# A recurrent block on eight cores: output product in two halves with the tokens added by VectorE, another order of the main attention, and weight chunks behind the first row

## The chip, the cores and the metric

The kernel runs on all eight cores of one Trainium2 chip, each on its own 512 tokens of 128 features. The time is the device time, in microseconds, of the slowest core. A core has TensorE (PE in the profile; its weight loads are PEld), VectorE (DVE), ScalarE (ACT), GpSimd (POOL) and SyncE (SP), which issues most of the DMAs. The engines run side by side and wait for one another through semaphores.

## The reference, cut to what matters

```python
xn = _layernorm(x, axis=-1)
s = attn(xn)     # one main head of width 256 (complex), softmax over 512 tokens, output product, bias
# ffn(xn):
x = _layernorm(src, ln1_g, ln1_b)                        # src is xn
q, k, v, p = ...                                         # 16 heads of width 8, positions by p
att = jax.nn.softmax((ac + bd) * scale, axis=-1)
attn_out = jnp.einsum('bhij,bjhd->bihd', att, v).reshape(Bs, Ss, Ds) @ wo
src = src + attn_out
x2 = _layernorm(src, ln2_g, ln2_b)
sel = jax.nn.sigmoid(x2 @ sel_w)
scores, idx = jax.lax.top_k(sel, K)                      # 4 of 32 experts
h = jax.nn.relu(jnp.einsum('bsd,edh->bseh', x2, keys))
moe_out = jnp.einsum('bseh,ehd,bse->bsd', h, values, gate)
g = silu(src + moe_out)
out = x0 + s * g                                         # x0: the input tokens
```

The first of the two attentions is called the main one here, the second the sixteen heads.

## The kernel before, in words

The order of every engine is written out by hand: each engine has one function, and semaphores tie them. The work comes in three stages.

**Front and heads.** Four quads of four heads (`NQ`), each in 16 ticks (`TICKS`). A tick is one score matmul pair of one head against 128 keys (L748, L749), with, for the next quad, rotations (L689) and guards (L704): a guard is a score whose row maxima (VectorE, L1088) are later subtracted. The maxima of a pair of heads are transposed (L715), copied by ScalarE (`rowmaxT`, L1337) and sent by SP into row 107 of `u_b` (L548, here a *row*). The scores of a pair, at ticks 0 and 8, wait for their row. Before the first quad there are 18 front steps, counted by m from -6 to 11. ScalarE takes the exponentials (L1404). SP also issues copies within a quad (L542), keys' rows from DRAM (L498 to L501), the copies of turned weights `own_weights(0)` and `own_weights(1)` (L510, four each; the second are for heads 8 to 15, first used in the later ticks of quad 0) and the weight chunks of the experts: 16 pieces of 128x512 (`chunk`, L491) into three places of `stage`. ScalarE rounds a chunk to its high part (L1350, `keys_hi`, `vals_hi`), GpSimd subtracts for the low part (L1527); VectorE does both for chunks 8, 10, 12 and 13. Chunks 0, 1, 2 are taken up by ScalarE in ticks 4, 8 and 11 of quad 0. ScalarE works strictly in order, so a chunk that is not there holds the exponential behind it.

**Between heads and experts.** The main attention: four key blocks, each a score (three matmuls, L866 to L868), a guard row added by a fourth (L872), an exponential (L1430) and an attend (eight matmuls recorded for four, L886). Two PSUM banks of `ps_turn` serve the four scores in turn, so score 2 waits for exponential 0. Beside it stands the path that leads on: the last heads' output is transposed (L770), scaled (L1126, L1128), transposed again (L896), copied by ScalarE to `attnT` (L1435) and multiplied with `wo` (L901) into one bank, `acc`, into which four matmuls with the unit matrix had put the tokens `xn` (L893). VectorE takes statistics from that bank (L1159, L1163, L1166), GpSimd the power (L1564), VectorE copies the sum to `src2` (L1167) and makes the normalised tokens `zn` (L1170), TensorE transposes them (L915), ScalarE makes `x2_hi` (L1441), VectorE `x2T` and `x2_lo` (L1173, L1175). With these the experts' hidden matmuls (L942, L943, L948) and the gate logits (L922) start. A first matmul of hidden slot 0 waits for `x2_hi`.

**Experts.** 32 hidden products; the gate is found by VectorE (L1179 to L1188), transposed (L974), copied by ScalarE (L1467), written to DRAM by SP (L593) and read back as rows over all partitions (L601). Ten experts take their gate row from a matmul (L955), the others from those copies (L1225). Then the products with the values (L965 to L968).

The lines that the change touches are in the kernel's tensor, vector, scalar and sync functions:

## Time and profile before

| | us |
|---|---|
| median of 3 runs | 166.49 |
| lowest and highest run | 165.99, 169.1 |
| the profiled execution | 167.47 |
| its span, slowest core (core 2) | 165.7 |
| spans of all cores | 162.7 to 165.7 |
| busy: TensorE, VectorE, ScalarE, GpSimd | 156.4, 119.2, 102.9, 101.1 |

The profiled execution's own time is 1.77 us longer than its span, since the span runs from the first to the last instruction. In a timeline a row gives start, length, engine, line, operation, output and inputs; the brackets at its end say how long the engine had stood idle before it and who released it. Several equal instructions in a row are one row, with their number. Matmuls are pipelined: the next starts before the length of the one before has passed.

### The profile page before, as it was taken

The page shows a single profiled execution, that of the slowest core. Times are in us where ns is not written, and L with a number is a line of the kernel's source. Part 1 is how long each engine was busy: PE and PEld are TensorE (multiplying, and loading weights), DVE is VectorE, ACT ScalarE, POOL GpSimd, SP SyncE. Part 2 cuts the span into 40 slices and gives each one's busy share as a digit, 9 for nine tenths or more (in the row PEclk, how much of TensorE's full clock was granted, in tenths as well). Part 3 has the DMA queues.
Part 4 walks back from the last instruction along what each step waited for, and adds up shares of the span by engine and source line. Part 5 has one row for each costly group of instructions (what it writes and reads, how often), then busy time and mean ns, then how long its engine had stood idle before and what let it go on. Part 6 is the DMA issues. An engine that isn't in the chain of part 4 may idle for free.

```text
span 165.7 us, 2465 instructions; the slowest of 8 cores (162.7 to 165.7 us)
## 1 busy us (share of the span) xinstructions
PE 156.4 (94%) x783; PEld 108.1 (65%) x783; DVE 119.2 (72%) x238; ACT 102.9 (62%) x196; POOL 101.1 (61%) x90
## 2 busy tenths in 40 slices
PE   6999998699999999999999999999998999999980
PEld 2447774576474756468465637888876888888970
DVE  4539999699596987979682872567467875699153
ACT  3086989598477895778585963536955391486021
POOL 5694767389878775699930330250059999997021
PEclk9999999999999999999999999999999999999999
DMA  5993451623230300313120244000048969000001
GB/s 115 261 277 126 126 163 47 105 75 91 64 103 17 115 0 6 112 25 95 64 91 1 74 122 129 0 0 4 18 96 333 358 246 319 40 4 0 0 0 65
DMA packets 7765, 16.10 MB, mean 97 GB/s; under 512 B 1156, under 2 KB 2632, under 8 KB 7752
## 3 DMA queue, kind: packets, MB, share of 16 engines
q1 hardware_dynamic: 7176, 14.76, 29.6%
q10 hardware_dynamic: 576, 1.18, 2.3%
q8 instruction: 6, 0.10, 0.2%
q14 instruction: 7, 0.06, 0.1%
HBM read 13.58 MB, written 0.85 MB: 87 GB/s over the span
## 4 chain that ended last, share of the span: by engine, by line
PE 85%; DMA 8%; DVE 2%; ACT 2%; issue 1%; POOL 1%; DVEq 0%
PE ps_acc L762 9%; PE ps_score L748 9%; PE ps_score L749 8%; PE ps_guard L704 5%; DMA k_b<-spill_gate 4%; PE ps_turn L704 4%; PE ps_acc L660 3%; PE ps_acc L968 3%; PE ps_acc L965 3%; PE ps_acc L966 3%; DMA u_b<-rowmaxT 2%; PE ps_turn L689 2%; PE ps_guard L886 2%; PE ps_turn L942 2%; PE ps_score L942 2%; PE ps_score L948 2%
## 5 line engine op out<-in xcount | busy, mean ns | idle before, releaser
L1088 DVE TENSOR_REDUCE rowmax<-ps_guard 128x1 f32<-128x512 f32 x34 | 22.8, 683 | 8.5 <-PE ps_guard L704 8.4
L1519 POOL TENSOR_TENSOR u_b<-rot_a,u_a 78x512 fp32r<-78x512 f32 x16 | 20.9, 1304 | 12.4 <-ACT u_a L1333 12.2
L748 PE MATMUL ps_score<-u_a,k_a 128*128 128x512 f32 x56 | 23.0, 411 | 2.0 <-DMA u_b<-rowmaxT 2.0
L1507 POOL TENSOR_TENSOR rot_a<-rot_a,rot_b 128x512 f32<-128x512 f32 x16 | 20.5, 1281 | 5.0 <-DVE rot_b L1084 4.8
L1572 POOL TENSOR_TENSOR u_b<-prob,u_a 128x512 fp32r<-128x512 f32 x12 | 15.2, 1295 | 12.1 <-ACT u_a L1458 12.1
L749 PE MATMUL ps_score<-u_b,k_b 107*128 107x512 f32 x56 | 22.1, 395 | 0.0
L1088 DVE TENSOR_REDUCE rowmax<-ps_turn 128x1 f32<-128x512 f32 x30 | 19.9, 683 | 1.2 <-PE ps_turn L704 1.1
L1404 ACT ACTIVATE prob<-ps_score 128x512 f32<-128x512 f32 x28 | 16.5, 597 | 6.3 <-PE ps_score L749 5.8
L1404 ACT ACTIVATE over_vals<-ps_score 128x512 f32<-128x512 f32 x24 | 14.0, 594 | 7.2 <-PE ps_score L749 7.2
L762 PE MATMUL ps_acc<-prob,vhead 128*32 128x512 f32 x64 | 16.5, 604 | 0.0
L748 PEld LDWEIGHTS ps_score<-u_a,k_a 128*128 128x128 f32 x56 | 10.5, 188 | 8.6 <-issue 4.5
L704 PE MATMUL ps_guard<-k_a,u_a 128*128 128x512 f32 x34 | 14.4, 433 | 0.3 <-ACT u_a L1333 0.3
L704 PE MATMUL ps_turn<-k_a,u_a 128*128 128x512 f32 x30 | 12.8, 426 | 0.0
L762 PE MATMUL ps_acc<-over_vals,vhead 128*32 128x512 f32 x48 | 12.6, 605 | 0.0
L749 PEld LDWEIGHTS ps_score<-u_b,k_b 107*128 107x128 f32 x56 | 10.6, 189 | 1.6
L1333 ACT ACTIVATE u_a<-rot_a 128x512 fp32r<-128x512 f32 x16 | 10.1, 630 | 2.3 <-POOL rot_a L1507 2.1
L1527 POOL TENSOR_TENSOR vals_lo<-stage,vals_hi 128x512 fp32r<-128x512 f32 x4 | 5.1, 1283 | 9.8 <-ACT vals_hi L1350 9.8
L704 PEld LDWEIGHTS ps_guard<-k_a,u_a 128*128 128x128 f32 x34 | 6.3, 188 | 7.1 <-issue 4.7
L1527 POOL TENSOR_TENSOR keys_lo<-stage,keys_hi 128x512 fp32r<-128x512 f32 x8 | 10.3, 1290 | 0.0
L1458 ACT ACTIVATE u_a<-prob 128x512 fp32r<-128x512 f32 x12 | 7.5, 630 | 4.3 <-DVE prob L1211 4.1
L968 PE MATMUL ps_acc<-u_b,vals_hi 128*128 128x512 f32 x24 | 9.5, 395 | 0.0
L966 PE MATMUL ps_acc<-u_a,vals_lo 128*128 128x512 f32 x24 | 9.4, 390 | 0.0
(268 smaller groups left out, 404.6 us busy)
## 6 DMA issues: line engine op xcount, KB each, us to landing
k_b<-spill_gate SPq DMA_DIRECT2D x6, 512.0 KB, 6.6
k_a<-spill_gate SPq DMA_DIRECT2D x5, 512.0 KB, 9.2
stage<-in_keys SPq DMA_DIRECT2D x8, 256.0 KB, 3.1
stage<-in_values SPq DMA_DIRECT2D x8, 256.0 KB, 2.9
u_b<-u_a SPq DMA_DIRECT2D x8, 112.0 KB
prob<-in_main SPq DMA_DIRECT2D x1, 643.0 KB, 10.2
tables_pack<-in_tables ACTq DMA_DIRECT2D x1, 512.0 KB, 10.3
spill_k<-u_b SPq DMA_DIRECT2D x2, 256.0 KB, 2.2
```

The source lines that it names most:

```text
L704: mm(o, u_a[:, slot(h), ib * P:(ib + 1) * P], k_a[:, slot(h), :], start=True, stop=True).then_inc(s["guard_ps"], 1)
L748: mm(o, k_a[:, slot(h), keys_at], u_a[:, slot(h), :], start=True, stop=False)
L749: mm(o, k_b[0:KB, slot(h), keys_at], u_b[0:KB, slot(h), :], start=False, stop=True)\
L762: i = mm(acc[32 * g:32 * g + 32, :], vhead[:, jb, c:c + 32], prob_of(q, jb, g), start=jb == 0, stop=jb == T - 1)
L966: mm(acc, vals_lo[:, e, :], hi, start=False, stop=False)
L968: mm(acc, vals_hi[:, e, :], lo, start=False, stop=e == HELD - 1).then_inc(s["moe_done"], 1)
L1088: eng.tensor_reduce(rowmax[:, n // TICKS, n % TICKS:n % TICKS + 1], work["guard", n][0], X, ALU.max)\
L1404: eng.activation(prob_of(q, jb, g), score_bank(k)[0], ACT.Exp, scale=HEAD_SCALE)\
L1507: eng.tensor_tensor(rot_a[:, h % 2, :], rot_a[:, h % 2, :], rot_b[:, h % 2, :], ALU.add)\
L1519: eng.tensor_tensor(u_b[0:D, slot(h), :], rot_a[0:D, h % 2, :], u_a[0:D, slot(h), :].bitcast(F32), ALU.subtract).then_inc(s["u_lo_done"], 1)
L1527: eng.tensor_tensor(lo, stage[:, c % STAGE, :], hi.bitcast(F32), ALU.subtract).then_inc(s["chunk_lo"], 1)
L1572: eng.tensor_tensor(lo, hidden_of(e), hi.bitcast(F32), ALU.subtract).then_inc(s["hid_lo_done"], 1)
```

## The change

Five pieces.

- `own_weights(1)`, `chunk(0)`, `chunk(1)` and `chunk(2)` are issued later on SP: chunk 0 at front step 11 instead of 4, `own_weights(1)` in tick 0 of quad 0 instead of front step 6, chunks 1 and 2 in ticks 4 and 5 of quad 0 instead of front step 11.
- The matmuls with the unit matrix go. The output product is made in two halves of two token blocks, each into a bank of its own (`acc` and bank 0 of `ps_score`), and ScalarE copies `attnT` in two halves.
- VectorE adds `xn` to each half while it writes `src2` to SBUF. It takes the statistics and `zn` from `src2`. The copy of the sum goes. Half 0's statistics stand between the two additions.
- TensorE's order of main scores, guards and attends: score 1 and guard 1 come ahead of the transposes of the attention output, and the attends are later by one place each; attend 3 stands before the experts' first matmul instead of behind hidden slots 0 and 1.
- ScalarE takes exponential 1 ahead of `attnT`, and exponential 3 ahead of `x2_hi`.

SP's order around the first two rows, before. `u_b<-rowmaxT` is a row, `vals_hi<-turn_w` the turned weights, `stage<-in_keys` a chunk:

```order
L542 DMA u_b<-u_a 28x1024
L491 DMA stage<-in_keys 128x512
L510 DMA vals_hi<-turn_w 32x2x256 x4
L548 DMA u_b<-rowmaxT 1x8x128
L542 DMA u_b<-u_a 28x1024
L498 DMA k_a<-spill_k 8x4x512
L500 DMA k_b<-spill_k 8x4x512
L501 DMA k_b<-spill_k 8x4x512
L491 DMA stage<-in_keys 128x512 x2
L548 DMA u_b<-rowmaxT 1x8x128
```

The same place of the changed kernel:

```order
L543 DMA u_b<-u_a 28x1024
L549 DMA u_b<-rowmaxT 1x8x128
L543 DMA u_b<-u_a 28x1024
L499 DMA k_a<-spill_k 8x4x512
L501 DMA k_b<-spill_k 8x4x512
L502 DMA k_b<-spill_k 8x4x512
L492 DMA stage<-in_keys 128x512
L511 DMA vals_hi<-turn_w 32x2x256 x4
L549 DMA u_b<-rowmaxT 1x8x128
L492 DMA stage<-in_keys 128x512 x2
```

One chunk and four copies have moved from ahead of the first row to between the keys' rows and the second row, and two chunks from ahead of the second row to behind it.

TensorE behind the last heads, before, from the transposes of the last heads' output (L770) to the first attend (L886):

```order
L770 MATMUL ps_acc<-first_pack,oT 128x128 x4
L893 MATMUL ps_acc<-xn,first_pack 128x128 x4
L896 MATMUL ps_acc<-first_pack,attn 128x128 x4
L866 MATMUL ps_turn<-turn_w 128x512
L867 MATMUL ps_turn<-turn_w,turn_q 128x512
L868 MATMUL ps_turn<-turn_q,turn_w 128x512
L901 MATMUL ps_acc<-late_pack,rot_b 128x128 x4
L872 MATMUL ps_turn<-turn_q,ones_all 128x512
L886 MATMUL ps_guard<-vmain,prob 128x129 x4
```

And now:

```order
L770 MATMUL ps_acc<-first_pack,oT 128x128 x4
L866 MATMUL ps_turn<-turn_w 128x512
L867 MATMUL ps_turn<-turn_w,turn_q 128x512
L868 MATMUL ps_turn<-turn_q,turn_w 128x512
L872 MATMUL ps_turn<-turn_q,ones_all 128x512
L896 MATMUL ps_acc<-first_pack,attn 128x128 x4
L866 MATMUL ps_turn<-turn_w 128x512
L867 MATMUL ps_turn<-turn_w,turn_q 128x512
L868 MATMUL ps_turn<-turn_q,turn_w 128x512
L903 MATMUL ps_acc<-late_pack,rot_b 128x128 x2
L903 MATMUL ps_score<-late_pack,rot_b 128x128 x2
L872 MATMUL ps_turn<-turn_q,ones_all 128x512
```

A whole score with its guard has moved between the two transposes, where the unit matmuls stood, and the product writes two banks.

TensorE at the experts' start, before, from the transposes of `zn` (L915) to hidden slot 2, the first into `ps_turn`:

```order
L915 MATMUL ps_acc<-first_pack,zn 128x128 x4
L886 MATMUL ps_guard<-vmain,prob 128x129 x4
L942 MATMUL ps_score<-k_a,keys_hi 128x512
L943 MATMUL ps_score<-k_a,keys_lo 128x512
L942 MATMUL ps_score<-k_a,keys_hi 128x512
L943 MATMUL ps_score<-k_a,keys_lo 128x512
L922 MATMUL ps_acc<-late_pack,xfT 128x32 x4
L948 MATMUL ps_score<-k_b,keys_hi 128x512 x2
L886 MATMUL ps_guard<-vmain,prob 128x129 x4
L942 MATMUL ps_turn<-k_a,keys_hi 128x512
```

And now:

```order
L916 MATMUL ps_acc<-first_pack,zn 128x128 x4
L886 MATMUL ps_guard<-vmain,prob 128x129 x4
L943 MATMUL ps_score<-k_a,keys_hi 128x512
L944 MATMUL ps_score<-k_a,keys_lo 128x512
L943 MATMUL ps_score<-k_a,keys_hi 128x512
L944 MATMUL ps_score<-k_a,keys_lo 128x512
L923 MATMUL ps_acc<-late_pack,xfT 128x32 x4
L949 MATMUL ps_score<-k_b,keys_hi 128x512 x2
L943 MATMUL ps_turn<-k_a,keys_hi 128x512
```

The attend behind the transposes is now the last one; the attend behind the low products is gone from there.

The diff:

```diff
--- before.py
+++ after.py
@@ -251,6 +251,7 @@
         moe_bank = [(ps_turn, ps_score)[t // 2][:, t % 2, 0:P] for t in range(T)]
         early_tokens, late_tokens = slice(T // 2 * P, S), slice(0, T // 2 * P)
         early_acc = ps_guard[:, 0, early_tokens]
+        wo_bank = (acc, ps_score[:, 0, :])
 
         names = ("no_score x_in first_in x_in2 front_in turn_in back_in tables_in key_a_in key_b_in main_in late_in half_set memset_done "
                  "stats_done mv_done var_ready rstd_ready zn_ready xn_ready zT_ps xfT_ready k_ps k_hi_done k_lo_done "
@@ -264,7 +265,7 @@
                  "chunk_hi chunk_lo chunk_hi_v chunk_lo_v pick_done xn_rstd bias_done main_hi_done main_lo_done mg_ps "
                  "mmax_done mrow_done mmaxT_ps mmaxT_done mainrow_in mscore_ps "
                  "mexp_done mpv_done rmain_done main_done "
-                 "attnT_ps attnT_ready wo_ps bstats bmv bvar brstd z2_ready z2T_ps x2T_ready x2_hi_done "
+                 "attnT_ps attnT_ready wo_ps src2_done bvar brstd z2_ready z2T_ps x2T_ready x2_hi_done "
                  "x2_lo_done logit_ps esel_done dve_chain gate_ready gateT_ps gateT_hi gateT_done hid_ps "
                  "relu_done gsel_ps stored_gated fused_gated hid_hi_done hid_lo_done held_hi_done held_lo_done "
                  "gate_rows_done gate_spilled "
@@ -566,18 +567,17 @@
 
             for m in front_steps:
                 moves(m - LEAD)
-                if m == 6:
-                    own_weights(1)
                 if m == 10:
                     quad_rows(1)
-                if m == 4:
+                if m == 11:
                     chunk(0)
-                if m == 11:
-                    for c in range(1, STAGE):
-                        chunk(c)
             for q in range(NQ):
                 for n in range(TICKS):
                     moves(TICKS * q + n)
+                    if q == 0 and n == 0:
+                        own_weights(1)
+                    if q == 0 and n in (4, 5):
+                        chunk(n - 3)
                     if q == NQ - 1 and n == MAIN_ROW + 2:
 
                         eng.wait_ge(s["mmaxT_done"], 1)
@@ -889,32 +889,33 @@
                 i.then_inc(s["mpv_done"], 1)
 
 
-            for t in range(T):
-                mm(acc[:, t * P:(t + 1) * P], ident, xn[:, t, :], start=t == 0, stop=False, skip_group_check=True)
+            main_score(1)
+            main_guard(1)
             wait("attn_done", NQ)
             for t in range(T):
                 i = tr(mis[:, t * P:(t + 1) * P], attn_flat[:, t, :], ident)
             i.then_inc(s["attnT_ps"], 1)
-            main_score(1)
-            wait("attnT_ready", 1)
-            for t in range(T):
-                i = mm(acc[:, t * P:(t + 1) * P], attnT[:, t * P:(t + 1) * P], wo, start=False, stop=t == T - 1,
-                       skip_group_check=True)
-            i.then_inc(s["wo_ps"], 1)
-            main_guard(1)
+            main_score(2)
+            for half in range(2):
+                wait("attnT_ready", half + 1)
+                for t in range(2):
+                    at = (2 * half + t) * P
+                    i = mm(wo_bank[half][:, t * P:(t + 1) * P], attnT[:, at:at + P], wo, start=t == 0, stop=t == 1,
+                           skip_group_check=True)
+                i.then_inc(s["wo_ps"], 1)
+            main_guard(2)
             main_attend(0)
-            main_score(2)
-            main_guard(2)
-            main_attend(1)
             main_score(3)
             main_guard(3)
+            main_attend(1)
+            main_attend(2)
 
 
             for t in range(T):
                 wait("z2_ready", t + 1)
                 i = tr(mis[:, t * P:(t + 1) * P], zn[:, t, :], ident)
             i.then_inc(s["z2T_ps"], 1)
-            main_attend(2)
+            main_attend(3)
 
             def logits():
                 wait("x2T_ready", 1)
@@ -985,7 +986,6 @@
                     wait("x2_lo_done", 1)
                     hidden_low(0)
                     hidden_low(1)
-                    main_attend(3)
             for t in range(HELD):
                 if t + ROWS_AHEAD < STORED:
                     gate_row(t + ROWS_AHEAD)
@@ -1153,21 +1153,28 @@
                         main_row()
 
             heads_out(NQ - 1)
-            wait("wo_ps", 1)
-            src2_ps = acc.rearrange("p (t d) -> p t d", t=T)
-            for t in range(T):
-                i = eng.bn_stats(stats[:, t, :], src2_ps[:, t, :])
-            i.then_inc(s["bstats"], 1)
-            wait("bstats", 1)
-            for t in range(T):
+            for half in range(2):
+                two = slice(2 * half, 2 * half + 2)
+                wait("wo_ps", half + 1)
+                eng.tensor_tensor(src2[:, two, :], wo_bank[half][:, 0:2 * P].rearrange("p (t d) -> p t d", t=2),
+                                  xn[:, two, :], ALU.add).then_inc(s["src2_done"], 1)
+                if half == 1:
+                    wait("stats_done", 1 + 1)
+                    for t in range(2):
+                        eng.bn_aggr(mv[:, t, :], stats[:, t, :])
+                wait("src2_done", half + 1)
+                for t in (2 * half, 2 * half + 1):
+                    i = eng.bn_stats(stats[:, t, :], src2[:, t, :])
+                i.then_inc(s["stats_done"], 1)
+            wait("stats_done", 1 + 2)
+            for t in (2, 3):
                 i = eng.bn_aggr(mv[:, t, :], stats[:, t, :])
-            i.then_inc(s["bmv"], 1)
-            wait("bmv", 1)
+            i.then_inc(s["mv_done"], 1)
+            wait("mv_done", 2)
             eng.tensor_scalar(var[:, 0, :], mv[:, :, 1], EPS, None, ALU.add).then_inc(s["bvar"], 1)
-            eng.tensor_copy(src2[:, :, :], src2_ps)
             wait("brstd", 1)
             for t in range(T):
-                eng.tensor_scalar(zn[:, t, :], src2_ps[:, t, :], mv[:, t, 0:1], rstd[:, 0, t:t + 1],
+                eng.tensor_scalar(zn[:, t, :], src2[:, t, :], mv[:, t, 0:1], rstd[:, 0, t:t + 1],
                                   ALU.subtract, ALU.mult).then_inc(s["z2_ready"], 1)
             wait("x2_hi_done", 1)
             eng.tensor_scalar(x2T[:, :], mis, norms[:, 2:3], norms[:, 3:4], ALU.mult, ALU.add).then_inc(s["x2T_ready"], 1)
@@ -1431,16 +1438,17 @@
                     .then_inc(s["mexp_done"], 1)
 
             main_exp(0)
+            main_exp(1)
             wait("attnT_ps", 1)
-            eng.activation(attnT[:, :], mis, ACT.Copy).then_inc(s["attnT_ready"], 1)
-            main_exp(1)
+            for tokens in (late_tokens, early_tokens):
+                eng.activation(attnT[:, tokens], mis[:, tokens], ACT.Copy).then_inc(s["attnT_ready"], 1)
             for c in LEFT:
                 chunk(c)
             main_exp(2)
+            main_exp(3)
             wait("z2T_ps", 1)
             eng.activation(x2_hi, mis, ACT.Identity, bias=norms[:, 3:4], scale=norms[:, 2:3])\
                 .then_inc(s["x2_hi_done"], 1)
-            main_exp(3)
             wait("logit_ps", 1)
             eng.activation(sel[:, :, :], acc[:, 0:T * E].rearrange("p (t e) -> p t e", t=T), ACT.Exp, scale=-1.0)\
                 .then_inc(s["esel_done"], 1)
```

## Rows read from the trace of the kernel before

**Rows 1.** view of the cores: span, mean granted clock of TensorE
```profile
core 2: 165.7 us, clock 0.999
...
core 5: 164.2 us, clock 0.991
```

**Rows 2.** waits, core 2, 24 to 36 us: total, times, longest
```profile
PE ps_score L748 <- DMA u_b<-rowmaxT: 2.0, 1, 2.0
```

**Rows 3.** timeline of core 2, SP: start, length in us, instruction
```profile
21.83 2.54 SPq L510 DMA_DIRECT2D vals_hi<-turn_w  x4
26.10 0.71 SPq L548 DMA_DIRECT2D u_b<-rowmaxT  x1
```

**Rows 4.** timeline of core 5, SP
```profile
22.94 3.76 SPq L510 DMA_DIRECT2D vals_hi<-turn_w  x4
26.81 0.71 SPq L548 DMA_DIRECT2D u_b<-rowmaxT  x1
...
30.91 0.87 SPq L491 DMA_DIRECT2D stage<-in_keys  x2
```

**Rows 5.** timeline of core 5, PE: score 0 and score 8
```profile
28.90 0.44 PE L748 MATMUL ps_score<-u_a,k_a 128*128 128x512 f32 x1
...
36.50 0.47 PE L748 MATMUL ps_score<-u_a,k_a 128*128 128x512 f32 x1
```

**Rows 6.** DMA queues of core 2, 27 to 28 us: packets, MB, share
```profile
q8 instruction: 1, 0.02, 8.4%
```

**Rows 7.** page, busy time of TensorE
```profile
PE 156.4 (94%) x783; PEld 108.1 (65%) x783; DVE 119.2 (72%) x238; ACT 102.9 (62%) x196; POOL 101.1 (61%) x90
```

**Rows 8.** timeline of core 2, PE, 97 to 128 us
```profile
101.57 1.06 PE L893 MATMUL ps_acc<-xn,first_pack 128*128 128x128 f32 x8
...
103.75 1.16 PE L901 MATMUL ps_acc<-late_pack,rot_b 128*128 128x128 f32 x8
...
110.32 0.47 PE L942 MATMUL ps_score<-k_a,keys_hi 128*128 128x512 f32 x1
...
112.68 1.05 PE L886 MATMUL ps_guard<-vmain,prob 128*128 128x129 f32 x8
...
116.34 0.60 PE L974 MATMUL ps_acc<-first_pack,rot_b 128*32 128x128 f32 x4
...
126.95 0.50 PE L942 MATMUL ps_turn<-k_a,keys_hi 128*128 128x512 f32 x1 [0.45 <-DVE oT L1225]
```

**Rows 9.** timeline of core 2, ACT, 97 to 128 us
```profile
101.33 0.60 ACT L1430 ACTIVATE prob<-ps_turn 128x512 f32<-128x512 f32 x1 [0.49 <-PE ps_turn L872]
103.10 0.60 ACT L1435 ACTIVATE rot_b<-ps_acc 128x512 f32<-128x512 f32 x1 [1.17 <-PE ps_acc L896]
...
109.40 0.78 ACT L1441 ACTIVATE k_a<-ps_acc,first_pack 128x512 fp32r<-128x512 f32 x1 [1.79 <-PE ps_acc L915]
```

**Rows 10.** timeline of core 2, DVE, 97 to 128 us
```profile
104.95 0.89 DVE L1159 BATCH_NORM_STATS2 stats<-ps_acc 128x6 f32<-128x128 f32 x4 [2.60 <-PE ps_acc L901]
...
106.29 0.17 DVE L1166 TENSOR_SCALAR var<-mv 128x4 f32<-128x4 f32 x1
...
107.61 1.37 DVE L1170 TENSOR_SCALAR zn<-ps_acc,mv,rstd 128x128 f32<-128x128 f32 x4 [0.56 <-POOL rstd L1564]
...
115.19 0.29 DVE L1188 TENSOR_TENSOR rot_b<-scored,others 128x128 f32<-128x128 f32 x1
```

**Rows 11.** single lines of core 2: ns min/median/max
```profile
L1058 DVE TENSOR_SCALAR zn<-xin,mv,rstd x4: 341/342/346, 6.4 to 7.2; 128x128 f32<-128x128 f32 x4
...
L1271 DVE TENSOR_TENSOR xnT<-ps_guard,xnT x1: 425/425/425, 157.4 to 157.4; 128x256 f32<-128x256 f32 x1
```

**Rows 12.** DMA issues of core 5, 22.5 to 27 us, then 33 to 41 us
```profile
stage<-in_keys SPq DMA_DIRECT2D x1, 256.0 KB, 4.4
...
stage<-in_keys SPq DMA_DIRECT2D x2, 256.0 KB, 3.0
```

**Rows 13.** timeline of core 5, ACT: chunk 1
```profile
37.74 0.62 ACT L1350 ACTIVATE keys_hi<-stage 128x512 fp32r<-128x512 f32 x1
```

## The prediction

> **What bounds the kernel now.** I read the spans of the cores first [rows 1]. Core 2, whose trace the profile shows, took 165.7 us; the next slowest, core 5, took 164.2 us. So 1.5 us of this execution belong to core 2 alone. The table of waits says where: TensorE waited 2.0 us for the copy of the first row of maxima [rows 2]. That copy was issued at 26.10 us [rows 3] and landed about 4.0 us later. On core 5 it was issued at 26.81 us [rows 4] and the first score ran at 28.90 us [rows 5], so there it landed in at most 2.09 us. During microsecond 27 to 28 of core 2 a code fetch of 0.02 MB held 8.4% of sixteen DMA engines, 1.3 us of one [rows 6]. I take the 2.0 us for a copy caught behind that fetch, not for a steady cost.
>
> Everywhere else TensorE bounds the time: it is busy for 156.4 of 165.7 us [rows 7]. So a change pays what it removes from TensorE's queue or from a wait of TensorE, and costs what it adds there. Behind the attention one chain can hold TensorE: tokens' statistics (VectorE), the power (GpSimd), the normalised tokens (VectorE), transposes (TensorE), the first operand of the experts (ScalarE). Its ends are in [rows 8 to 10].
>
> The profiled execution took 167.47 us, 1.77 us more than its span. With core 5 as the slowest it would have been 164.2 + 1.77 = 165.97 us, which is the lowest run shown (165.99). The median shown, 166.49, lies between these two.
>
> **The change, part by part.** I follow core 2 for the back and core 5 for the front.
>
> (a) *The eight unit-matrix matmuls go.* They take TensorE from 101.57 to 102.46 us, 0.89 us; their record reads 1.06 us because the last one's end overlaps the next [rows 8]. Main score 1 and its guard now stand there, so the transposes that wait for the attention output no longer wait.
>
> (b) *Output product in two halves.* ScalarE now runs the second main exponential ahead of the copy of the transposed attention. Its guard matmul stands 1.46 us behind the first guard (0.44 for the transposes of the last heads, 1.02 for score and guard), and the first exponential started at 101.33 [rows 9], so the second is in work from 102.8 us and frees the engine at 103.3 us. A 512-column copy took 0.60 us, from 103.10 us [rows 9]; a half costs about 0.4 us, so the first half is ready at about 103.70, as the whole was before. The product starts at 103.75 as now [rows 8], and its first half ends 0.46 us ahead of the whole.
>
> (c) *Statistics.* Before: from the start of the statistics (104.95) to the start of the variance step (106.29) it is 1.34 us [rows 10], 0.89 of it four statistics and 0.45 the aggregates and hand-overs. Now VectorE starts at 104.49 with an addition of 128x256 from PSUM; the same kind took 0.42 us [rows 11]. Then two statistics 0.45, second addition 0.42 less 0.1 of overlap, two statistics 0.45, and the aggregates and hand-overs 0.50: 104.49 + 2.14 gives about 106.64. The variance step is 0.35 us later, and so is the power on GpSimd behind it. The 0.68 us copy of the sum that goes was hidden beside that power, so it is worth nothing.
>
> (d) *Normalised tokens from SBUF.* From PSUM four took 1.37 us; from SBUF the same operation has a mean of 0.34 us instead of 0.40, and the last of four starts 0.8 us behind the first, so four take about 1.12 us [rows 10, 11]. So 0.25 us of the 0.35 come back: last token at 109.08 instead of 108.98. The Trainium skill (VectorE: DVE Perf Modes, "The TRN2 errata") says that operations reading SBUF pay a fixed extra latency for every instruction, which speaks against this step; here the row from SBUF is the shorter one, and the sum goes by the row. By that rule alone nothing of the 0.25 would come back.
>
> (e) *Where TensorE then stands.* ScalarE's operand x2_hi starts 0.42 us behind the last token (109.40 now) and takes 0.78 us; the experts' first matmul follows at 110.32 [rows 8, 9]. All this moves 0.10 us later, to 110.42. The last attend (0.81 us, 112.68 to 113.49) now lies ahead of that point, in time that TensorE would wait: by its queue (transposes done at 109.25, attend 0.81) it would be there at 110.06. So hidden slot 2 starts 2.36 us after the first matmul, at 112.78 instead of 113.49: **0.71 us gained**. Bounds: if the chain did not bind, 1.07; if zn were as slow as from PSUM and the three added hand-overs cost 0.1 us each more, 0.16.
>
> (f) *Does the gate chain follow?* The gate is ready at 115.48 and its transposes run at 116.34 [rows 8, 10], 0.86 us of slack. The gate becomes 0.10 later, the transposes 0.71 earlier: 115.58 against 115.63, just enough. From there ScalarE's copy, the two DMAs and the first fused product move with TensorE, and the 0.45 us wait at 126.95 stays [rows 8].
>
> (g) *Front: SP's queue.* The three weight chunks and the four copies of turned weights leave their place before the first row. On core 2 the copies were issued from 21.83 us, 2.54 us long [rows 3], and SP then stood idle until 26.10; nobody waited for it. So nothing is gained by freeing SP early: 0. Behind the first row it costs. On core 5 chunk 0 goes out at 30.91 as now [rows 4], 0.5 us; then 0.1 and the copies, 2.54; then the **second row**, at about 34.1 us. With 2.09 us it lands at 36.2; score 8, which needs it, ran at 36.50 [rows 5]. It fits by 0.3 us.
>
> (h) *Chunk 1* goes out 0.7 us after that row, at 34.8 instead of about 31.3 [rows 4]. A chunk lands 3.0 us (core 5, 33 to 41 us) to 4.4 us (22.5 to 27 us) after its issue [rows 12], so at 37.8 to 39.2; ScalarE takes it at 37.74 [rows 13] with the next exponential queued behind it, for which TensorE waits three scores later. I take the near end, a pair of chunks as here, 3.0 to 3.3: 0.1 to 0.4 us of ScalarE, and **0.2 us lost** for TensorE. Bounds: 0, and 1.4. Chunk 2 has 2 us more and is hidden.
>
> Sum: -0.71 + 0.2 = -0.5 us. Against the profiled execution with its stall: 167.0 us; without it: 165.5. The median run shown moves from 166.49 to **166.0 us**.
>
> **Rivals.**
>
> *A, slower: the second row comes late.* The copies of turned weights are not always 2.54 us: on core 5 they were 3.76 [rows 4]. At 1.22 us more the second row goes out at 35.3 and lands at 37.4 against 36.5: TensorE waits 0.9 us, and chunk 1 adds 0.3. It decides once the copies take more than 2.8 us on the core that ends last. Net -0.71 + 1.2 = +0.5: 167.0 us; with a chunk at 4.4 us instead of 3.0, up to 167.9. For it: the long issue is in the trace. Against: it may have come from the code fetch, which need not fall there again. 0.2.
>
> *B: the first row was late because of what stood ahead of it, and is now safe.* Then executions like the one profiled lose their 1.5 us, and front costs are nil: 165.97 - 0.71 = 165.3 us. Against it: on core 2 SP had issued the last copy by 24.37 us, 1.7 us before the row, and the fetch came at 27. The Trainium skill (DMA: Bandwidth & Descriptors, "Queues, rings and completion order") says that a semaphore's increment lands only after every earlier write of its DMA engine, across that engine's queues; by that rule a code fetch holds the row back whatever SP's order is, and B would gain only from the chunks. 0.15.
>
> *C: the statistics chain takes back what TensorE saves.* Two extra additions and three hand-overs on VectorE, all ahead of the power. At the low bound of (e) the back gains 0.16, the front costs 0.2: 166.5 us. 0.15.
>
> *D: the time is as in my sum.* 0.5.
>
> **How the numbers follow.** Time 166.0, the likeliest. A at its upper end and an execution with a fetch behind a row make 167.5; B with the chain not binding (165.97 - 1.07) makes 164.9. Range 164.8 to 167.5. A difference under 2% (3.3 us) is about what a measurement of this kernel can tell from no change. All four cases lie inside it, so same 0.94; 0.03 is left on each side, for a stall removed on every core or for one added in all quarters.
>
> **What would show it.** (a, e): the first L943 at about 110.4 us on a core without a stall in front, ps_turn's L943 right behind L949 with no attend between; TensorE idle 0.2 to 0.4 us before the first. (c, d): L1177 four in 1.1 us, the power 0.3 to 0.4 us later relative to the product. (g, h): the second row's issue directly behind L511, no wait of score 8 for it, ScalarE's second keys_hi behind a DMA wait of up to 0.4 us. TensorE's L748 waiting for the second row, or ScalarE waits over 0.8 us for a chunk would make A; a first row that never lands late on any core over several executions would make B. Wrong altogether would be TensorE idle over 1 us at any place other than these.

## The result

| | before | changed kernel |
|---|---|---|
| median time | 166.51 us | 169.55 us |
| lowest run | 165.99 us | 167.46 us |
| profiled execution: spans of the cores | 162.7 to 165.7 us | 164.1 to 170.3 us |

The ratio of the times is 1.0141, with a 95% interval of 1.0094 to 1.0188: slower, by about 2.3 us, where I forecast 0.5 us less. The ratio and the 2.3 us compare undisturbed executions alone (medians 168.8 and 166.4 us), the medians in the table take in all of them, and the profiled execution of the changed kernel is its slowest. The loss is under 2%, but the time lies above my range (164.8 to 167.5).

The view of the cores, where I look first. Before it read 165.7 us at a clock of 0.999 for the slowest core [rows 1]; now:

```profile
core 0: 170.3 us, clock 0.974
core 1: 164.1 us, clock 0.993
core 2: 164.4 us, clock 0.998
...
core 7: 167.1 us, clock 0.983
```

So there are two losses: one on every core, and one on a few cores whose clock is lower.

**The loss on every core.** The timeline of core 2, from main score 0 over the place behind the output product to hidden slot 2 (start, length in us; in brackets the idle time ahead of it and what ended it):

```profile
98.61 0.50 PE L866 MATMUL ps_turn<-turn_w 128*128 128x512 f32 x1
...
102.16 0.70 PE L903 MATMUL ps_acc<-late_pack,rot_b 128*128 128x128 f32 x4
...
105.01 0.17 DVE L1174 TENSOR_SCALAR var<-mv 128x4 f32<-128x4 f32 x1
105.26 1.04 POOL L1572 TENSOR_TENSOR rstd<-var,minus_half 128x4 f32<-128x4 f32 x1 [9.97 <-DVE var L1174]
106.27 2.48 POOL L1535 TENSOR_TENSOR vals_lo<-stage,vals_hi 128x512 fp32r<-128x512 f32 x2
106.33 3.02 DVE L1177 TENSOR_SCALAR zn<-rot_a,mv,rstd 128x128 f32<-128x128 f32 x4 [1.15 <-POOL rstd L1572]
...
107.67 0.33 PE L916 MATMUL ps_acc<-first_pack,zn 128*128 128x128 f32 x1 [0.52 <-DVE zn L1177]
...
108.89 0.84 PE L916 MATMUL ps_acc<-first_pack,zn 128*128 128x128 f32 x3 [0.89 <-DVE zn L1177]
109.77 0.78 ACT L1450 ACTIVATE k_a<-ps_acc,first_pack 128x512 fp32r<-128x512 f32 x1 [3.77 <-PE ps_acc L916]
...
110.69 0.47 PE L943 MATMUL ps_score<-k_a,keys_hi 128*128 128x512 f32 x1
...
113.06 0.40 PE L943 MATMUL ps_turn<-k_a,keys_hi 128*128 128x512 f32 x1
```

The same in the kernel before:

```profile
100.11 0.50 PE L866 MATMUL ps_turn<-turn_w 128*128 128x512 f32 x1
...
107.55 2.51 POOL L1527 TENSOR_TENSOR vals_lo<-stage,vals_hi 128x512 fp32r<-128x512 f32 x2
...
113.49 0.48 PE L942 MATMUL ps_turn<-k_a,keys_hi 128*128 128x512 f32 x1
```

Up to the variance all is as I had it. Then four operations on 128x128 that I had put at 1.12 us take 3.02 us. They start 0.06 us behind two of GpSimd's subtractions of 128x512, 1.24 us each. The first transposition of zn runs 1.40 us after GpSimd's row starts, the other three from 1.22 us later on: one zn comes out as the first subtraction ends, and the others as the second does. TensorE waits 0.52 and 0.89 us. From main score 0 to hidden slot 2 it is now 98.61 to 113.06, 14.45 us, against 13.38 before (100.11 to 113.49): 1.07 us more, where I had 0.71 less. All cores without a lower clock show 14.4 us here. In the kernel before the same two subtractions stood beside zn as well (107.55 and 107.61), and the four took 1.37 us [rows 10], reading PSUM.

**The loss on a few cores.** The windows of core 0 (length; busy time of PE, PEld, DVE, ACT, POOL; granted clock; DMA share; GB/s):

```profile
110.00:112.00 2.00, 1.27 (x10) 0.89 (x8) 1.86 (x2) 0.00 (x0) 2.00 (x3) 1.00 0.00 0
112.00:114.00 2.00, 1.30 (x7) 1.07 (x8) 1.16 (x3) 0.42 (x1) 0.56 (x1) 0.87 0.00 0
114.00:116.00 2.00, 2.00 (x9) 1.81 (x9) 1.50 (x2) 0.36 (x1) 0.00 (x0) 0.50 0.00 0
116.00:118.00 2.00, 2.00 (x13) 1.77 (x12) 0.00 (x0) 0.19 (x1) 0.00 (x0) 0.77 0.00 0
```

TensorE is busy for only 1.27 and 1.30 of 2 us while zn is held, and right behind that the granted clock goes to 0.50, the lower level, 1.2 GHz, until the window of 116 to 118. Core 7 shows the same (0.53, 0.61). No core of the kernel before does; there the clock falls only at the very end, from 160 us on. The stretch from main score 0 to hidden slot 2 takes 15.76 and 15.74 us on cores 0 and 7, 1.3 us more than on the other six.

**The front of core 0.** Here SyncE, ScalarE and TensorE together:

```profile
35.09 0.91 SPq L492 DMA_DIRECT2D stage<-in_keys  x2
...
39.85 0.63 ACT L1357 ACTIVATE keys_hi<-stage 128x512 fp32r<-128x512 f32 x1 [1.95 <-DMA stage<-in_keys]
...
41.02 0.50 PE L748 MATMUL ps_score<-u_a,k_a 128*128 128x512 f32 x1 [1.63 <-ACT over_vals L1411]
```

Chunk 1, issued at 35.09, lands only 4.8 us later; ScalarE stands 1.95 us, TensorE 1.63, and another spell at the lower clock follows (0.50 from 42 to 44 us). From score 0 to main score 0 this core needs 73.5 us; the others need 70.1 to 70.5, and before it was 69.8 to 70.2. The readings above are tested below.

### The profile page after: what moved, and what is told of

Same layout as the page of the kernel before. It is cut to its first block, busy times and chain, and to the rows that moved or that the text cites. A ratio compares the mean times of both kernels' runs of the same rounds, so it can differ in the third digit from the quotient of the medians.

```text
span 170.3 us, 2451 instructions; the slowest of 8 cores (164.1 to 170.3 us)
## 1 busy us (share of the span) xinstructions
PE 160.0 (94%) x775; PEld 109.2 (64%) x775; DVE 121.0 (71%) x239; ACT 102.8 (60%) x197; POOL 101.2 (59%) x90
## 4 chain that ended last, share of the span: by engine, by line
PE 64%; DMA 8%; issue 7%; ACT 7%; DVE 6%; POOL 4%; SPq 3%; DVEq 0%; POOLq 0%
PE ps_acc L762 8%; PE ps_score L748 7%; PE ps_score L749 6%; DMA k_b<-spill_gate 4%; PE ps_acc L660 4%; PE ps_guard L704 4%; PE ps_acc L966 3%; PE ps_acc L969 3%; PE ps_acc L967 3%; DMA stage<-in_keys 3%; PE ps_turn L704 2%; PE ps_score L943 2%; PE ps_score L944 2%; PE ps_turn L943 2%; PE ps_score L949 2%
## 5 line engine op out<-in xcount | busy, mean ns | idle before, releaser
L762 PE MATMUL ps_acc<-prob,vhead 128*32 128x512 f32 x64 | 17.4, 632 | 0.0
L704 PE MATMUL ps_guard<-k_a,u_a 128*128 128x512 f32 x34 | 14.4, 433 | 0.2 <-ACT u_a L1340 0.2
L762 PE MATMUL ps_acc<-over_vals,vhead 128*32 128x512 f32 x48 | 13.5, 643 | 0.0
L1535 POOL TENSOR_TENSOR keys_lo<-stage,keys_hi 128x512 fp32r<-128x512 f32 x8 | 10.3, 1285 | 1.6 <-ACT keys_hi L1357 1.6
```

The lines of the kernel that those rows point to most:

```text
L704: mm(o, u_a[:, slot(h), ib * P:(ib + 1) * P], k_a[:, slot(h), :], start=True, stop=True).then_inc(s["guard_ps"], 1)
L762: i = mm(acc[32 * g:32 * g + 32, :], vhead[:, jb, c:c + 32], prob_of(q, jb, g), start=jb == 0, stop=jb == T - 1)
L1535: eng.tensor_tensor(lo, stage[:, c % STAGE, :], hi.bitcast(F32), ALU.subtract).then_inc(s["chunk_lo"], 1)
```

## The experiments

The ratios are to the kernel before on the same chip (medians 166.1 to 166.3 us), with 95% intervals. Three chips were used, for the first four, the next four and the last four kernels, so kernels of different groups are compared by their ratios.

**The two parts of the change apart.** One kernel is the kernel before with SyncE's new order alone, the other the changed kernel with SyncE's old order. These lines (cuts marked) make the first out of the kernel before; the second has them undone:

```
-                if m == 6:
-                    own_weights(1)
...
-                if m == 4:
+                if m == 11:
                     chunk(0)
-                if m == 11:
-                    for c in range(1, STAGE):
-                        chunk(c)
...
+                    if q == 0 and n == 0:
+                        own_weights(1)
+                    if q == 0 and n in (4, 5):
+                        chunk(n - 3)
```

> The kernel before with SP's new order alone (chunk 0, the second turned weights, chunks 1 and 2 behind the first row). Theory F (the chunks are now late in some executions and not in others): the cores without a late chunk keep 163.5 to 164.2 us, one or two cores of an execution wait 1.5 to 2.5 us for chunk 1 on ScalarE and carry a spell of the lower TensorE clock behind it, so the slowest core is at 165.5 to 168 us and the median about 1 us above the kernel before. Rival G (all of the loss lies behind the attention): no difference, 166.5 us. Rival B of the prediction (the first row is safe now): 0.5 to 1 us faster.

> The changed kernel with SP's order of before, that is all of the change but the front. Theory P (VectorE's four zn operations read and write SBUF alone and stand still while GpSimd's two vals_lo subtractions run): four zn take 3.0 us, TensorE waits 1.4 us ahead of the transposes of zn, every core loses about 0.6 us against before, and some cores get a spell at the lower clock behind that wait, 1 to 2 us more: median 167.5 to 168.5. Rival: if the front carries the whole loss, this kernel is at 165.8, 0.7 us faster.

Measured: front alone 166.96 us, 1.0041 (1.0022 to 1.0060); back alone 169.26 us, 1.0173 (1.0144 to 1.0203). Most of the loss is the back's. The two parts add up to 3.7 us, the whole change lost 2.3 (1.6 to 3.1 by its interval); this difference stays open. The front did less than I expected of it: two cores waited 1.15 and 1.11 us in all for chunks, not 1.5 to 2.5, and none shows a lower clock behind that. The cores of the back alone fall in two groups; core 6 is one of three that have the lower clock behind zn:

```profile
core 0: 164.0 us, clock 0.997
...
core 4: 166.3 us, clock 0.985
core 5: 166.7 us, clock 0.984
core 6: 166.9 us, clock 0.983
```

```profile
108.00:110.00 2.00, 0.99 (x4) 0.57 (x5) 1.80 (x4) 0.00 (x0) 1.20 (x1) 1.00 0.00 0
110.00:112.00 2.00, 2.00 (x10) 1.98 (x10) 0.93 (x2) 0.78 (x1) 0.00 (x0) 0.53 0.00 0
112.00:114.00 2.00, 2.00 (x10) 1.65 (x8) 0.57 (x1) 0.00 (x0) 0.00 (x0) 0.62 0.00 0
```

**GpSimd's subtractions moved behind zn**, in the back alone and in the whole change:

```
+            wait("z2_ready", T)
             for c in LEFT:
                 chunk(c)
```

> As the one before, and GpSimd waits for the four zn before it takes up the last two vals_lo subtractions. Theory P: four zn take 1.1 to 1.2 us, TensorE waits at most 0.4 us in one place, the first hidden matmul follows 0.5 us or less behind where it stood, hidden slot 2 is 0.7 us earlier than in the kernel before, and no clock spell behind it: median 165.8. Rival Q (zn is slow because its input was written by VectorE just before, or because the two-engine hand-over is slow): zn stays at 3.0 us and the time as in the run without the wait.

> The whole change, with GpSimd's wait for zn. Theory F with P: the back's gain of 0.7 us, the front's late chunks remain: about 1 us above the run with the front of before, 166.8 us. If the front costs nothing, the same as that run, 165.8.

Measured: back alone 165.50 us, 0.9950 (0.9935 to 0.9965); whole change 166.12 us, 0.9995 (0.9976 to 1.0013). The timeline of core 2 of the first:

```profile
106.56 1.12 DVE L1178 TENSOR_SCALAR zn<-rot_a,mv,rstd 128x128 f32<-128x128 f32 x4 [1.15 <-POOL rstd L1573]
...
107.22 0.84 PE L917 MATMUL ps_acc<-first_pack,zn 128*128 128x128 f32 x4
107.75 2.52 POOL L1536 TENSOR_TENSOR vals_lo<-stage,vals_hi 128x512 fp32r<-128x512 f32 x2 [1.23 <-DVE zn L1178]
```

The four take the 1.12 us of my sum, TensorE has no wait ahead of the transpositions, and no core shows the lower clock there. From main score 0 to hidden slot 2 all eight cores take 12.6 us, 0.8 less than before (13.4) and 1.8 less than with zn held (14.4). So the collision with GpSimd's two operations costs 3.8 us of 169.3. This kernel is faster than both. The whole change lies 0.6 us above it, where I had expected about 1.

**Is it the source of zn?** The kernel before, zn reading the copy in SBUF:

```
-            eng.tensor_copy(src2[:, :, :], src2_ps)
+            eng.tensor_copy(src2[:, :, :], src2_ps).then_inc(s["bmv"], 1)
             wait("brstd", 1)
+            wait("bmv", 2)
             for t in range(T):
-                eng.tensor_scalar(zn[:, t, :], src2_ps[:, t, :], mv[:, t, 0:1], rstd[:, 0, t:t + 1],
+                eng.tensor_scalar(zn[:, t, :], src2[:, t, :], mv[:, t, 0:1], rstd[:, 0, t:t + 1],
```

> The kernel before, with one operand changed: the four operations that make zn read the tokens' copy in SBUF (src2) and not the product's bank, and wait for that copy, which ends before the inverse deviation is there. Nothing else moves: same orders on TensorE, GpSimd, SyncE. Theory one, the source decides: the four operations last 3.0 us beside GpSimd's two subtractions of 128x512 (1.37 us in the kernel before at the same place, beside the same two), the first transposition waits about 0.5 us and the second about 0.9, the next matmuls start 1.3 to 1.5 us later than in the kernel before, the clock falls to its lower level behind that on some cores, and the time is 167.5 to 169.5. Rival: what held zn in the changed kernel was something of its new place (its later start, the order of the scores, the banks): then the four last 1.1 to 1.4 us here and the time is that of the kernel before, 166.3.

Measured: 167.71 us, 1.0107 (1.0092 to 1.0122). Core 6:

```profile
106.27 2.51 POOL L1528 TENSOR_TENSOR vals_lo<-stage,vals_hi 128x512 fp32r<-128x512 f32 x2
106.33 3.04 DVE L1171 TENSOR_SCALAR zn<-rot_a,mv,rstd 128x128 f32<-128x128 f32 x4 [0.56 <-POOL rstd L1565]
...
107.70 0.33 PE L915 MATMUL ps_acc<-first_pack,zn 128*128 128x128 f32 x1 [0.19 <-DVE zn L1171]
...
108.92 0.84 PE L915 MATMUL ps_acc<-first_pack,zn 128*128 128x128 f32 x3 [0.90 <-DVE zn L1171]
```

One operand in SBUF turns 1.37 into 3.04 us, in the old order of everything else. The time rises by 1.64 us, as much as zn does (1.67). The stretch from main score 0 to hidden slot 2 is 15.1 us on all eight cores, 1.7 longer. The first theory holds in that. It missed in two things: TensorE waits 0.19 us for the first token instead of 0.5, and the clock fell on no core. So holding and clock are two things.

**Is the rest the clock?** The back alone, with TensorE given something to do in the two gaps:

```
+            wait("src2_done", 1)
             for t in range(T):
+                for n in range((2, 4, 0, 0)[t]):
+                    mm(acc[:, n * P:(n + 1) * P], ident, xn[:, n, :])
                 wait("z2_ready", t + 1)
```

> The back part of the change alone, as before, with six matmuls of 128x128x128 more on TensorE (unused results, into the product's first bank, which nobody reads any more): two ahead of the wait for the first zn, four ahead of the wait for the second. They last about 0.22 us each and fill the two gaps of 0.52 and 0.89 us in which TensorE stood; zn is as late as before. If part of the loss is the clock's fall behind the gaps, it is gone here: zn still lasts 3.0 us, no core shows a granted clock of 0.50 to 0.63 at 110 to 118 us, and the time is that of the kernel before plus 0.5 to 0.8 us, 166.7 to 167.2. If the loss of the back part (3.0 us, 169.3 against 166.3) is the wait and what queues behind it, and the clock is only a companion, the time stays at 169.0 or above.

Measured: 166.93 us, 1.0057 (1.0044 to 1.0070). Core 6, matmuls between the held tokens, and the clock behind them:

```profile
105.65 3.02 DVE L1181 TENSOR_SCALAR zn<-rot_a,mv,rstd 128x128 f32<-128x128 f32 x4 [1.15 <-POOL rstd L1576]
...
106.31 0.61 PE L918 MATMUL ps_acc<-xn,first_pack 128*128 128x128 f32 x4
106.99 0.33 PE L920 MATMUL ps_acc<-first_pack,zn 128*128 128x128 f32 x1
107.16 1.06 PE L918 MATMUL ps_acc<-xn,first_pack 128*128 128x128 f32 x8
108.21 0.84 PE L920 MATMUL ps_acc<-first_pack,zn 128*128 128x128 f32 x3
```

```profile
110.00:112.00 2.00, 1.98 (x13) 1.82 (x14) 1.41 (x2) 0.00 (x0) 0.00 (x0) 1.00 0.00 0
```

zn is as late as ever, and the ratio is 1.16% lower, 1.9 us. All eight cores take 14.4 us from main score 0 to hidden slot 2, and none has a granted clock under 0.9 there; in the back alone cores 4 to 6 took 15.7 and the others 14.4. With six matmuls more, whose results nobody reads, the kernel is faster: the clock was that part of the loss.

The account of the back, by differences of ratios: without the collision -0.5% (-0.8 us); zn held +1.07% (+1.8 us, zn itself 1.90 longer); the clock +1.16% (+1.9 us); together the +1.7% of the back alone. For zn the traces give the same, 1.84 us. For the clock they give 1.3 us on a core that has it. Executions without a trace show cores with a mean clock down to 0.966, against 0.983 to 0.985 in the traced one, so longer spells there may make up the rest; that is not shown. It fits that of the changed kernel's eight executions the five with a core under 0.99 took 168.8 us or more, and the other three 167.5, 167.7 and 169.2.

**Which half of the front costs?** All kernels below have the GpSimd wait, so the collision is out. One keeps of the front's diff above only the weights' lines (chunks as before), one only the chunks' lines (weights at m 6):

```
(weights only)
-                if m == 6:
-                    own_weights(1)
...
+                    if q == 0 and n == 0:
+                        own_weights(1)
```

> The back part with GpSimd's chunks behind zn (165.5), and of the front part only the move of the own weights behind the first row; the chunks of vals are issued where the kernel before issues them. With the whole front the time was 166.1, 0.6 more. If the move of the weights costs this (the second row's DMA stands behind their 2.6 to 3.8 us on SyncE, and score 8 waits for it), the time is 165.9 to 166.2. If the late chunks cost it, the time is 165.5.

> The mirror of the run before it: the back part with GpSimd's chunks behind zn, and of the front part only the later chunks of vals (chunk 0 at the twelfth step of the first loop, chunks 1 and 2 behind the first row); the own weights stay ahead of the first row. If the late chunks cost the 0.6 us of the front (ScalarE stands at the split of a chunk that has not landed, and the exponentials of the next score stand behind it), the time is 165.9 to 166.2. If the weights cost it, the time is 165.5, or under it by up to 0.2 since chunks no longer stand ahead of the first row.

Measured: weights only 165.34 us, 0.9963 (0.9949 to 0.9977); chunks only 165.11 us, 0.9947 (0.9933 to 0.9960). Each result clears its own half and points at the other, so it takes both.

The weights are not free of cost, though. Core 2 of the weights-only kernel, at the second row:

```profile
34.12 0.71 SPq L549 DMA_DIRECT2D u_b<-rowmaxT  x1
...
35.08 1.15 ACT L1412 ACTIVATE prob<-ps_score 128x512 f32<-128x512 f32 x2
...
36.52 0.47 PE L749 MATMUL ps_score<-u_a,k_a 128*128 128x512 f32 x1 [0.69 <-ACT prob L1412]
```

The bracket names ScalarE. But score 8 needs only the first of these two exponentials, which ended at about 35.7; where ScalarE does release it (all cores of the kernel before), score 8 follows 0.15 us behind. Here it is 0.85 us. On core 3 it is 0.88; on four others it is 0.21 to 0.41, and there score 8 runs 2.05 to 2.07 us behind the issue of the second row, about the time that I had for its landing. This puts the wait, up to 0.7 us, on the second row: it is what I had priced as rival A, here too small to show in the median. It is argued from these times, as the profile gives no landing for the row, and other transfers can do a little of the same: two cores of the back alone have 0.38 and 0.43 with the row issued over 3.3 us before. With the whole front no core has more than 0.19.

In the chunks-only trace there is one more sight of the late first row, on core 5: issued at 25.41, with a code fetch of 0.02 MB between 26 and 27 us (5.9% of sixteen DMA engines), and score 0 only at 29.21:

```profile
29.21 0.47 PE L748 MATMUL ps_score<-u_a,k_a 128*128 128x512 f32 x1 [1.53 <-DMA u_b<-rowmaxT]
```

Then four on one chip, the first with one DMA of the whole change elsewhere:

```
                     if q == 0 and n == 0:
+                        chunk(1)
                         own_weights(1)
-                    if q == 0 and n in (4, 5):
-                        chunk(n - 3)
+                    if q == 0 and n == 5:
+                        chunk(2)
```

> The whole change with GpSimd's chunks behind zn, and one DMA in another place: chunk 1 is issued ahead of the own weights, at about 31.4 us and not at 34.8; the second row stays behind the weights. Theory: the front costs time only where chunk 1 lands after ScalarE wants to split it (waits of 0.20 to 0.66 us in the traces with the whole front, none to 0.22 with one half of it), because its issue then stands behind the weights and behind the second row. Then no wait for chunk 1 is left, score 0 to the first main score takes 70.1 us on the cores, and the ratio to the kernel before is that of the kernel without the front part, 0.995 or less. Rival: it is the second row behind the weights with the chunks around it, whichever chunk it is: the ratio stays at 0.998 to 1.000.

> The whole change with GpSimd's chunks behind zn once more, now on the same chip as the three beside it: ratio to the kernel before 0.998 to 1.001 (it was 0.9995), if the 0.6 us of the front are the kernel's and not the chip's.

> The back part alone with GpSimd's chunks behind zn once more: ratio 0.994 to 0.996 (it was 0.995), 0.5 us or more under the run beside it that has the whole front.

> The back part with GpSimd's chunks behind zn and only the chunks of the front moved, once more: ratio 0.9935 to 0.996 (it was 0.9947). The question is whether leaving the first row free of chunks is worth anything over the run beside it that has no front part: by the theory of late chunks alone the two are equal to 0.1 us, and with a gain of the first row this one is lower by 0.2 us.

Measured:

| | us | ratio |
|---|---|---|
| whole change, chunk 1 first | 166.47 | 0.9999 (0.9973 to 1.0025) |
| whole change | 166.16 | 0.9988 (0.9962 to 1.0013) |
| old front | 165.53 | 0.9952 (0.9933 to 0.9972) |
| chunks only | 165.58 | 0.9955 (0.9932 to 0.9979) |

The 0.6 us came again (the intervals of the second and third row overlap a little here; those of the first pair, 0.9950 and 0.9995, did not), and moving chunk 1 did not bring them back: my theory of chunk 1 alone fell. Leaving the first row free of chunks gained nothing that can be measured (last two rows). The trace with chunk 1 first says why the theory fell. Core 1, SyncE, ScalarE and TensorE:

```profile
30.75 0.87 SPq L492 DMA_DIRECT2D stage<-in_keys  x2
31.71 2.60 SPq L511 DMA_DIRECT2D vals_hi<-turn_w  x4
34.36 0.71 SPq L549 DMA_DIRECT2D u_b<-rowmaxT  x1
...
35.16 0.63 ACT L1358 ACTIVATE keys_hi<-stage 128x512 fp32r<-128x512 f32 x1 [0.97 <-DMA stage<-in_keys]
...
36.69 1.07 ACT L1412 ACTIVATE prob<-ps_score 128x512 f32<-128x512 f32 x2
...
38.21 0.47 PE L749 MATMUL ps_score<-u_a,k_a 128*128 128x512 f32 x1 [0.86 <-ACT prob L1412]
```

This is chunk 0, issued at 30.75 just ahead of the weights' copies, and not there at 34.2, when ScalarE wants it. And score 8 runs 0.93 us behind its exponential and 3.85 us behind the issue of the second row: the second row is late as well, so the rival of that expectation has a part in it. With the whole change it is now one, now the other; core 7 of that run:

```profile
34.02 0.63 ACT L1357 ACTIVATE keys_hi<-stage 128x512 fp32r<-128x512 f32 x1 [0.38 <-DMA stage<-in_keys]
...
38.90 0.63 ACT L1357 ACTIVATE keys_hi<-stage 128x512 fp32r<-128x512 f32 x1 [1.26 <-DMA stage<-in_keys]
```

What these waits cost shows in the stretch from score 0 to main score 0, 69.9 to 70.4 us on most cores without one (70.5 and 70.6 on the two cores of the weights-only kernel whose second row is late): 71.7 with waits for chunks of 1.64 us (whole change, core 7), 71.2 and 71.1 with 1.15 and 1.11 (front only, cores 1 and 6), 70.3 to 70.7 with 0.4 to 0.7, and 71.8 with 0.97 and the late second row (chunk 1 first). About 1 us for 1 us. The slowest of eight cores sets the time, and each of the five traces with chunks and weights both late has a core that waits 0.66 us or more. In six traces with the old front (before, back only, zn from SBUF, the fill, and the two with the GpSimd wait) no core has such a wait; with the weights or the chunks alone, at most 0.22 us. So in these traces the price needs chunk 0 issued late, directly ahead of the copies, or chunk 1 behind them, and a late second row can add to it. Why transfers land late beside those copies (bandwidth, or the queue's order) I did not measure.

## Why the prediction was wrong, step by step

**Step (d) failed**: "four take about 1.12 us". The 342 ns were taken from a place where GpSimd does something else [rows 11]:

```profile
6.31 1.01 POOL L1501 TENSOR_TENSOR rstd<-var,minus_half 128x4 f32<-128x4 f32 x1
6.38 1.12 DVE L1058 TENSOR_SCALAR zn<-xin,mv,rstd 128x128 f32<-128x128 f32 x4 [1.06 <-POOL rstd L1499]
```

A power on 128x4 beside them does not hold the four operations (1.12 us); two subtractions of 128x512 do. The right question was what GpSimd does at the new place, and [rows 10] had half of the answer in them: 1.37 us beside the subtractions, with a PSUM source. In place of 1.12 us the run shows 3.02, and 1.12 only once the subtractions are out of the way.

That the subtractions hold zn, and zn from SBUF alone, is shown by the runs; what holds it inside the chip is not. The Trainium skill (SBUF — State Buffer, "SBUF: two separate sides") says that VectorE and GpSimd share one pair of SBUF ports as an exclusive lock, and that the one that starts first keeps it for the whole instruction while the other blocks. The traces agree for the subtractions: GpSimd starts 0.06 us earlier and is not lengthened (2.48 to 2.52 us with zn beside it or alone), and zn comes out only as a subtraction ends. For the power they do not: it starts 0.07 us ahead of zn and lasts 1.01 us, and zn is not held; the measurement decides, and whether it is the size or the operation that makes the difference, no run here tests. The Trainium skill (VectorE: DVE Perf Modes, "Mode 2×_2P") says that one way of running VectorE reads one source tensor over both of its SBUF ports, and that a PSUM source cannot, since PSUM has one read port. It fits that zn from PSUM was not held and zn from SBUF was. The rule that I did weigh, a fixed extra latency of SBUF sources, does not show: with GpSimd out of the way four zn took 1.12 us from SBUF.

**The end of (e) failed with it**, in two sizes: 1.9 us more of zn, and a thing that no step had, the clock. I forecast TensorE idle 0.2 to 0.4 us ahead of the first hidden matmul, and there it held (about 0.3, from the end of the last attend, 110.38, to 110.69); ahead of the transpositions of zn, where I had nothing, it stood 1.4. By my own list of signs that is "wrong altogether". And I took idle time as costing only itself. A core that loses the clock pays 1.3 us more in the traces, and the kernel 1.9 us by its ratio. The first hidden matmul came 12.1 us behind main score 0 where I had 10.3; from there to hidden slot 2 it is 2.37 us, as forecast (2.36). My low bound for (e), a gain of 0.16, did not hold since it bounded zn by its time from PSUM, which I took for the worse of the two.

**(a) to (c) held.** The product started at 102.16, the variance 2.85 us behind it; before it was 2.54 (103.75 to 106.29), so 0.31 later, against 0.35. With the collision out, the gain of the back is 0.8 us (0.995 of 166.3, and 13.4 to 12.6 in the traces) against 0.71: the mechanism of (e) is right when (d) is. So is (f): from hidden slot 2 to the end the cores take 51.3 to 52.4 us, as before (51.3 to 52.2).

**(g) and (h): right in kind, too small.** The second row went out directly behind the copies, and in the changed kernel no core's TensorE waited for it, though not by the 0.3 us that I had: on core 7 score 8 ran 2.13 us behind its issue. The late chunk was there as a bound (up to 1.4 us), but I took 0.2. Measured: 0.6 to 0.7 us, since I priced one core's typical landing (3.0 us) and not the latest of eight cores' (up to 4.8). And I had not thought of chunk 0, which I left at "0.5 us" of SyncE.

**The rivals.** A had the right side, but its wait is not what made the changed kernel slower: the copies took 2.61 to 2.93 us and not 3.76, and TensorE did not wait for the second row. It did in two kernels of the experiments, up to 0.7 us with the weights alone and 0.86 with chunk 1 first. B fell: front alone is slower by 0.4%, not faster. The late first row came once more with only the chunks moved, again beside a code fetch, so it can be late without chunks ahead of it; whether the weights' place matters for it is open, as it is rare, and that the fetch is the cause is argued from two sights. C named the right chain (statistics, zn) but only its extra additions, which were on time. D's sum holds for the back in the kernel with the GpSimd wait; the front costs 0.4 to 0.5 us more than it has. I had no case in which GpSimd's own queue gets in VectorE's way, though both rows stood at the same microsecond in the timeline of the kernel before (107.55 and 107.61).

What stays open: why the clock falls on some cores and not on others with the same two gaps (three of eight in one execution, two in another); why transfers land late beside the copies of turned weights; and why the parts add up to more than the whole.

## What to carry to other kernels

Before an operand of VectorE moves from PSUM to SBUF, look at what GpSimd does in that microsecond; a duration from elsewhere in the trace is only good where the other engines do the same beside it. A gap of TensorE can cost twice, its length and the clock behind it; here it paid to fill a wait with matmuls that nobody needed. Where a bracket names an engine that had long been done, look for the transfer that the instruction also needs. And what is issued later must be priced by the latest landing over all cores, for every transfer that is moved or that the moved ones now run beside.

## What the runs showed of the hardware

- Four VectorE operations on 128x128 f32, SBUF to SBUF, take 1.12 us with GpSimd idle, 1.11 to 1.12 us beside a GpSimd power on 128x4 (1.01 us), and 3.02 to 3.04 us beside two GpSimd subtractions of 128x512; from PSUM 1.37 us beside the same two. GpSimd's two take 2.5 us in each case.
- Behind waits of 0.52 and 0.89 us the granted clock fell to the lower level on three of eight cores in one execution and on two in another, for 1.3 us more of time; behind 0.19 and 0.90 us on none; with matmuls in the gaps on none.
- A chunk of 256 KB landed 3.0 to 4.8 us after its issue, depending on its place, core and execution; a 4 KB row let score 8 run 2.05 to 2.07 us after its issue on four cores of one kernel, and only after 3.85 us on a core of another.
